# Eight sequences through a gated four-layer model: seams between causal layers and the order of a quantized feed-forward

## The edit

In the first layer of the stack the second of two consecutive normalizations is worked out from the first one's statistics (GpSimd takes both inverse deviations), and rows are normalized once with the product. The gate-bias products of that layer are issued after the routing products; those of the second layer after the first hidden products. Gathered token rows are awaited lane by lane. In the second layer the mean over a sequence is a product with a column of 1/T on TensorE, and the normalized rows are written straight to their place. In l3f the first half's rows are normalized and quantized within the attention before, the two halves are interleaved in 16 units (lane and 512 columns), the inner rows are scaled and rounded by ScalarE, and scaling and adding of the output are one instruction. All turning of this phase goes through one bank. The counts of idle products change. The diff, cut to its core, mostly added lines (the old TensorE order of l3f, and the small steps from largest value to scale, which stay on VectorE, are left out):

```diff
+        gate_bank, up_bank, turn_bank, down_bank = [bank[5], bank[0], bank[2]], [bank[6], bank[1], bank[3]], bank_bf[4], bank[7]
...
+        def turned_second(j, c):
+            return (bank_t[j][:, c * T:(c + 1) * T] if j < 3 else bank_t[2][:, (KC + c) * T:(KC + c + 1) * T])
+        def keep_second(act, p, it, g, b):
+            for j in range(LANES):
+                act.wait_ge(*p["turned"].at(it, 1, 3 if j == 2 else j))
+                for c in range(KC):
+                    last = act.activation(h2w[j][:, it, c * T:(c + 1) * T], turned_second(j, c), ACT.Identity,
                                           bias=b[:, c:c + 1], scale=g[:, c:c + 1])
                 last.then_inc(p["xT_ready"].sem, 1)
...
+            def rstds_twice(group):
+                of, n = slice(group * LANES, (group + 1) * LANES), 4 + 5 * group
+                a, b = tiny[:, 15, :], tiny[:, 18, :]
+                g.wait_ge(s_xrstd, use["f0"] + group + 1)
+                g.tensor_tensor(a, x_rstd[:, of], x_rstd[:, of], ALU.mult).then_inc(s_half, 1)
+                g.wait_ge(s_half, n + 1)
+                g.tensor_tensor(b, a, x_mv[:, :, 1], ALU.mult).then_inc(s_half, 1)
+                g.wait_ge(s_half, n + 2)
+                g.tensor_scalar(a, b, EPS, None, ALU.add).then_inc(s_half, 1)
+                g.wait_ge(s_half, n + 3)
+                g.tensor_tensor(b, a, minus_half[0:T, :], ALU.pow).then_inc(s_half, 1)
+                g.wait_ge(s_half, n + 4)
+                g.tensor_tensor(tiny[:, 16 + group, :], b, x_rstd[:, of], ALU.mult).then_inc(s_half, 1)
...
+            def relu_of(u):
+                act.wait_ge(*p["g_u_out"].at(0, 0, u))
+                act.activation(ga[u % 4], gate_bank[u % 3][0:T, :], ACT.Relu).then_inc(p["g_relu"].sem, 1)
+            def square_of(u):
+                act.wait_ge(*p["g_relu"].at(0, 0, u))
+                act.activation(ga[u % 4], ga[u % 4], ACT.Square).then_inc(p["g_sq"].sem, 1)
+            def round_rows(it, j):
+                if j % 2 == 0:
+                    act.wait_ge(*p["tiny_done"].at(0, 10 + 5 * it + 4))
+                act.activation(h_rows[it][j], h_rows[it][j], ACT.Identity, bias=round_col[0:T, :],
+                               scale=tinies[it][:, 12, j:j + 1]).then_inc(p["rounded"].sem, 1)
+            relu_of(0)
+            for u in range(1, 2 * UNITS):
+                if u == UNITS:
+                    square_of(u - 1)
+                relu_of(u)
+                if u != UNITS:
+                    square_of(u - 1)
+                if u in (UNITS + 1, UNITS + 2):
+                    round_rows(0, 2 * (u - UNITS) - 2)
+                    round_rows(0, 2 * (u - UNITS) - 1)
+            square_of(2 * UNITS - 1)
+            for j in range(LANES):
+                round_rows(1, j)
...
+            def turn_second(it):
+                p = p_f[1]
+                keep_busy(pe, bank_t[3], 14)
+                for j in range(LANES):
+                    pe.wait_ge(*p["normed"].at(0, NORM_A2 + it, j))
+                    for c in range(KC):
+                        last = pe.matmul(bank[7][:, j * KC + c:j * KC + c + 1], xn[j][:, c * P:(c + 1) * P],
+                                         tiny[:, 14, 0:1], start=True, stop=True)
+                last.then_inc(p["hmean_sum"].sem, 1)
+                for j in range(LANES):
+                    for c in range(KC):
+                        last = pe.transpose(turned_second(j, c), xn[j][:, c * P:(c + 1) * P], ident[0:T, 0:T])
+                    last.then_inc(p["turned"].sem, 1)
...
                 pe.wait_ge(*p["acc_kept"].at(1, 0, LANES - 1))
-                add_gate_bias(p, l, 0)
-
                 if l == 1:
                     items = ITERS * SEQ_ITEMS
+                    pe.wait_ge(*p["g_val"].at(1, 0, LANES - 1))
                     pair_hidden(0)
+                    add_gate_bias(p, l, 0)
                     for n in range(items):
...
-                add_gate_bias(p_f[0], 0, 1)
+                for i in range(ITERS):
+                    add_gate_bias(p_f[0], 0, i)
...
+            def turn_quantized(it):
+                p = p_l3f
+                if it:
+                    pe.wait_ge(*p["xq_ready"].at(0, 0, LANES - 1))
+                for j in range(LANES):
+                    pe.wait_ge(*p["quantized"].at(0, it, j))
+                    for c in range(KC):
+                        last = pe.transpose(turn_bank[:, (j * KC + c) * T:(j * KC + c + 1) * T],
+                                            qx[j][:, c * P:(c + 1) * P], ident_bf[0:T, 0:T])
+                    last.then_inc(p["turned"].sem, 1)
...
+                    turn_quantized(0)
...
+            def gate_up_of(u):
+                it, j, h = u // UNITS, u % UNITS // 2, u % 2
+                if h == 0:
+                    pe.wait_ge(*p["xq_ready"].at(it, 0, j))
+                if u >= 3:
+                    pe.wait_ge(*p["h_part"].at(0, 0, u - 3))
+                elif u:
+                    pe.wait_ge(*p_l3x["x_added"].at(ITERS - 1, 0, 2 * u - 1))
+                for dst, w in ((gate_bank[u % 3], w_tg), (up_bank[u % 3], w_tu)):
+                    last = matmuls(pe, dst[0:T, :], [(xqT[j][:, c, :], w[:, c, h * 512:(h + 1) * 512])
+                                                     for c in range(KC)])
+                last.then_inc(p["g_u_out"].sem, 1)
+            def turn_hidden(it, j):
+                if j:
+                    pe.wait_ge(*p["q2T_ready"].at(it, 0, j - 1))
+                else:
+                    pe.wait_ge(*(p["q2T_ready"].at(0, 0, LANES - 1) if it else p["xq_ready"].at(1, 0, LANES - 1)))
+                pe.wait_ge(*p["quantized"].at(0, 2 + it, j))
+                for c in range(8):
+                    last = pe.transpose(turn_bank[:, c * T:(c + 1) * T], hq[j][:, c * P:(c + 1) * P],
+                                        ident_bf[0:T, 0:T])
+                last.then_inc(p["q2_turned"].sem, 1)
+            def down_of(it, j):
+                if it or j:
+                    pe.wait_ge(*p["x_added"].at(it, 0, j - 1))
+                pe.wait_ge(*p["q2T_ready"].at(it, 0, j))
+                matmuls(pe, down_bank[0:T, 0:C], [(hqT[j][:, c, :], w_td[:, c, :]) for c in range(8)])\
+                    .then_inc(p["proj_out"].sem, 1)
             pe.wait_ge(s_tern, 9)
...
+            for u in range(UNITS):
+                gate_up_of(u)
+            pe.wait_ge(*p["xq_ready"].at(0, 0, LANES - 1))
+            keep_busy(pe, bank[4], 20)
+            turn_quantized(1)
+            for u in range(UNITS, UNITS + 3):
+                gate_up_of(u)
+            turn_hidden(0, 0)
+            gate_up_of(UNITS + 3)
+            gate_up_of(UNITS + 4)
+            down_of(0, 0)
+            turn_hidden(0, 1)
+            gate_up_of(UNITS + 5)
+            gate_up_of(UNITS + 6)
+            down_of(0, 1)
+            turn_hidden(0, 2)
+            gate_up_of(UNITS + 7)
+            down_of(0, 2)
+            turn_hidden(0, 3)
+            down_of(0, 3)
+            pe.wait_ge(*p["h_part"].at(0, 0, UNITS + 5))
+            keep_busy(pe, bank[0], 20)
+            for j in range(LANES):
+                turn_hidden(1, j)
+                if j:
+                    down_of(1, j - 1)
+            down_of(1, LANES - 1)
...
+            def add_tokens(it, j):
+                v.wait_ge(s_yg[j], TOP2 * (it + 1) * 16)
+                for k in range(TOP2):
...
+            def norm_twice(p, it, dst, lanes_of):
+                v.wait_ge(s_half, 4 + 5 * (it + 1))
+                for j in lanes_of:
+                    b = it * LANES + j
+                    v.tensor_scalar(dst[j], X[:, b, :], x_mean[:, b:b + 1], tiny[:, 16 + it, j:j + 1], ALU.subtract,
+                                    ALU.mult).then_inc(p["normed"].sem, 1)
...
+                    v.wait_ge(*p["hmean_sum"].at(it))
+                    for c in range(KC):
+                        last = v.tensor_scalar(hmean[:, 1, :, c], three(bank[7][:, 0:LANES * KC], LANES)[:, :, c],
+                                               normf[:, 6, c:c + 1],
+                                               normf[:, 7, c:c + 1], ALU.mult, ALU.add)
+                    last.then_inc(p["hmean_ready"].sem, 1)
...
+                    norm_twice(p, 0, xn, lanes_of)
+                    norm_once(p, 0, lanes_of)
+                    x_stats(v, use["f0"] + 1, 1)
+                    attend_vector(v, af[l], p, 0, {1: lambda: norm_twice(p, 1, y, (0, 1)), 2: lambda: norm_twice(p, 1, y, (2, 3)),
+                                                   4: lambda: norm_once(p, 1, (0, 1)), 5: lambda: norm_once(p, 1, (2, 3))})
...
+            def normalize_x(it):
+                x_norm(v, "l3f", p_l3f, it, lambda j: x_rows[it][j])
+            def largest_x(it):
+                for j in range(LANES):
+                    v.wait_ge(*p_l3f["normed"].at(it, 0, j))
+                    v.tensor_reduce(tinies[it][:, 0, j:j + 1], x_rows[it][j], AX_X, ALU.max, apply_absolute_value=True)\
```

(121 more changed lines are left out.)

321 lines of the change are left out of this document (131 added, 190 removed).

## The program it belongs to

```python
def _ffn_of_layer_2(x):                      # called on layernorm(x)
    for l in range(2):
        x = x + _attn(_ln(x, ln1_w[l], ln1_b[l]), ...)       # causal
        h = _ln(x, ln2_w[l], ln2_b[l])
        moe = _token_moe if l % 2 == 0 else _seq_moe         # _seq_moe gates by h.mean(axis=1)
        x = x + moe(h, ...)
    return x

def act_quant(x):
    scale = 127.0 / clip(max(abs(x), axis=-1), EPS)
    return clip(round(x * scale), -128.0, 127.0) / scale
...
g = bitlinear(x, w_gate)                     # act_quant(x) @ weight_quant(w).T
u = bitlinear(x, w_up)
h = square(relu(g)) * u                      # 1024 inner columns
return bitlinear(h, w_down)
```

## Baseline

| what | value |
|---|---|
| time, median of 3 runs | 1778.86 us (1778.26 to 1780.99) |
| the profiled execution's own time | 1784.46 us |
| its span in the profile | 1783.0 us |
| TensorE busy (PE) | 1638.3 us, 92% |
| VectorE busy (DVE) | 753.5 us, 42% |
| ScalarE busy (ACT) | 683.7 us, 38% |
| GpSimd busy (POOL) | 240.9 us, 14% |
| share of TensorE in the chain that ended last | 67% |

### Profiler output for the unedited kernel

One profiled execution on the slowest core, in us unless ns is written; L12 is line 12 of the kernel. 1 busy time (PEld: TensorE's weight loads), 2 busy tenths in 40 slices (PEclk: granted clock), 3 DMA queues, 4 the chain that ended last, 5 costly groups with the idle time before them and its releaser, 6 DMA issues.

```text
span 1783.0 us, 33294 instructions
## 1 busy us (share of the span) xinstructions
PE 1638.3 (92%) x12645; PEld 1352.7 (76%) x12645; DVE 753.5 (42%) x2673; ACT 683.7 (38%) x2168; POOL 240.9 (14%) x376
## 2 busy tenths in 40 slices
PE   7999989889999999998699978889999999999987
PEld 5787877688987777775488966768987777777765
DVE  2534454421026667753011137761124443444466
ACT  2614422322017666644123316643234442444322
POOL 2022100000001111111311123146000000000000
PEclk9999999899999999898599989979999999999988
DMA  9500011349310101300599810226930001000000
GB/s 314 188 1 2 1 39 35 107 152 302 53 45 7 51 2 56 115 1 1 195 330 314 276 38 22 96 76 197 296 129 1 1 1 36 1 1 1 1 1 21
DMA packets 103257, 156.45 MB, mean 88 GB/s; under 512 B 12231, under 2 KB 80959, under 8 KB 102535
## 3 DMA queue, kind: packets, MB, share of 16 engines
q1 hardware_dynamic: 97515, 143.53, 24.8%
q0 software_dynamic: 3552, 9.18, 1.5%
q10 hardware_dynamic: 2048, 1.84, 0.3%
HBM read 147.31 MB, written 11.67 MB: 89 GB/s over the span
## 4 chain that ended last, share of the span: by engine, by line
PE 67%; ACT 7%; DVE 6%; issue 3%; DMA 2%; POOL 1%; SPq 0%; DVEq 0%; ACTq 0%; POOLq 0%
PE psum L539 42%; PE psum L608 5%; PE psum L592 5%; ACT arena L809 4%; PE psum L632 4%; PE psum L886 3%; PE psum L508 2%; DMA moe_b<-in_moe_b 1%; POOL token_rows L1169 1%; PE psum L873 1%; PE psum L1610 1%; PE psum L1611 1%; PE psum L640 1%; ACT arena L532 1%; ACT arena L821 1%
## 5 line engine op out<-in xcount | busy, mean ns | idle before, releaser
L809 ACT ACTIVATE arena<-arena,rowmin 112x375 f32<-112x375 f32 (+1 forms) x584 | 292.9, 509 | 180.3 <-DVE rowmin L726 180.1
L539 PE MATMUL psum<-arena,region 128*128 128x112 f32 (+2 forms) x1920 | 322.8, 326 | 5.4 <-DMA arena<-in_ctxT 1.9
L539 PEld LDWEIGHTS psum<-arena,region 128*128 128x128 f32 x1920 | 261.1, 196 | 66.8 <-issue 3.9
L539 PE MATMUL psum<-region,arena 128*125 128x128 f32 (+5 forms) x1696 | 245.6, 297 | 10.1 <-DVE arena L2193 3.9
L539 PEld LDWEIGHTS psum<-region,arena 128*125 128x125 f32 (+2 forms) x1696 | 208.4, 184 | 46.3 <-issue 21.5
L608 PEld LDWEIGHTS psum<-identity,arena 112*125 112x125 f32 (+1 forms) x1240 | 143.2, 178 | 62.7 <-ACT arena L821 17.2
L608 PE MATMUL psum<-identity,arena 112*125 112x112 f32 (+1 forms) x1240 | 169.6, 280 | 18.2 <-ACT arena L821 5.1
L539 PE MATMUL psum<-arena 128*128 128x128 f32 (+4 forms) x896 | 140.3, 316 | 0.5 <-DMA moe_b<-in_moe_b 0.5
L539 PEld LDWEIGHTS psum<-arena 128*128 128x128 f32 (+2 forms) x896 | 126.1, 192 | 12.1 <-issue 1.6
L592 PE MATMUL psum<-arena 32*112 32x375 f32 (+3 forms) x912 | 134.1, 482 | 0.5 <-DVE arena L704 0.4
L508 PE MATMUL psum<-identity 128*128 128x128 f32 x936 | 118.6, 284 | 16.3 <-DMA token_rows<-arena,token_slots 13.4
(11 more groups left out here) (265 smaller groups left out, 1893.7 us busy)
## 6 DMA issues: line engine op xcount, KB each, us to landing
stream<-in_moe_w SPq DMA_DIRECT2D x36, 1024.0 KB, 7.4
arena<-in_moe_w SPq DMA_DIRECT2D x36, 1024.0 KB, 7.3
arena<-in_ctxT SPq DMA_DIRECT2D x32, 375.0 KB, 4.6
stream<-in_e_wg SPq DMA_DIRECT2D x8, 512.0 KB, 4.3
stream<-in_e_wu SPq DMA_DIRECT2D x8, 512.0 KB, 5.4
stream<-in_e_wd SPq DMA_DIRECT2D x8, 512.0 KB, 6.3
region<-in_e_wg SPq DMA_DIRECT2D x8, 512.0 KB, 7.5
region<-in_e_wu SPq DMA_DIRECT2D x8, 512.0 KB, 8.1
```

Source lines behind the costliest of these rows:

```text
L539: last = pe.matmul(dst, l, r, start=(i == 0), stop=(i == n - 1))
L809: last = act.activation(e, e, ACT.Exp, bias=rowmin[:, j, n:n + 1], scale=-1.0, accum_out=rowsum[:, j, h:h + 1])
```

## A guess before measuring

The prediction took the kernel to be bound by one chain through TensorE, which stands still at seams worked by VectorE or ScalarE. Savings 17 + 5 + 6 + 3 + 4 + 2 = 37 gave 1778.9 - 37 = 1742 us; range 1728 to 1757.

## Measured

Change in run time: -2.4%.

| | before | changed |
|---|---|---|
| median time | 1778.86 us | 1735.42 us (1732.70 to 1739.89, 4 runs) |
| ratio of the times | 1 | 0.9756, 95% interval 0.9733 to 0.9780 |
| span of the profiled execution | 1783.0 us | 1738.5 us |

The kernel became 43.4 us faster. The first part of the profile's page after gives the totals: TensorE is busy 35.7 us less (1638.3 before; 126 of its instructions of idle products are gone), VectorE 16.0 us less, ScalarE 7.5 us more. They don't say where the time went.

What follows compares the result with a forecast made beforehand.

Steps and rivals of the forecast that it cites:

- The tail: Quantized feed-forward at the end, 81 us in two successive halves: predicted to save 17 us, leaving a stage of 64.
- moving the scaling of the inner rows to ScalarE: Quantized feed-forward: counted as nothing; VectorE loses work, but its in-order queue waits for ScalarE's two squares and relus.
- the three overlaps: Quantized feed-forward: first half's normalization and quantization during attention 8.4 us, second half's between products 4, down projection and add 5.
- The entry of the decoder stack: From last gated add to attention's VectorE work, 11.1 us: both rstds ready beforehand leave about 6, 5 saved.
- The bias products ahead of the routing: First gate-bias products, 9.0 us ahead of the routing products: moved to where TensorE waits for routing, 6 us saved.
- Waiting for gathered rows lane by lane: Adds at 1056.31: adding tokens lane by lane brings them forward, 3 us saved.
- The mean on TensorE: Around the row at 1122.93: mean taken on TensorE, copies no longer awaited, 2 us in each half, 4 in the sum.
- the later bias of the second causal layer: Gate-bias products of that layer, issued later: 2 us saved.
- The strongest way to the other side: Tail's interleaved queues stall one another; tail grows 27 us, eating 20 saved elsewhere: 1786 us; chance of slower 0.04.

## Afterwards

### Why the prediction was right

Main cause: the quantized feed-forward at the end no longer runs its two halves one after the other. Its stage, from the last projection to the end of the span, went from 81.0 to 64.3 us. With the old feed-forward put back alone the kernel took 1750.8 us in place of 1735.4, and the stage 79.9 us. That is 15 to 18 of 43 us (18 beside the changed kernel's second set of runs, 1732.5). The rest are seams: 9 to 12 at the entry of the decoder stack, about 8 up to the last attention, where the shorter bias products carry 6 to 7, about 9 to 15 around the token experts, where no experiment separates the causes, and up to 2 in the second causal layer. The upper ends add up to more than 43, as the only profiled execution of the kernel before was 5.6 us above its median.

The predicted time, 1742 us (a saving of 37), was 6.6 us above the measured 1735.4, inside the range. It is right in where the time was lost; that the sum came so close is partly luck, as its largest term holds two errors that cancel. Its terms, one by one:

- The tail was to save 17 us and saved 16.7, but one step of it failed: that moving the scaling of the inner rows to ScalarE costs and brings nothing. With the scaling put back on VectorE and all else left changed, the stage took 56.9 us in place of 64.3 (62.8 to 64.4 in five traces) and the kernel 1723.6. So the rest of the change to this stage was worth 24.1 us (81.0 - 56.9), more than the 17.4 that I credited for the three overlaps, and the move to ScalarE gave 7.4 back. The two errors cancelled. What I had named, that VectorE's queue then waits for ScalarE, which has relus and squares to do first, is what happened; I didn't price it. By busy time the move looks right, since VectorE was busy for 57.4 of the old stage's 81.0 us and ScalarE for 17.9. But the first half's first scaling began 4.7 us after its scale was ready, behind two relus that waited for TensorE and a square, and another relu and square (1.0 us) stood between the second scaling and the third. VectorE stood still for 7.6 us in all (5.25 + 0.44 + 1.44 + 0.44) before its four quantizing operations, and TensorE behind it for 4.35 us, after which the granted clock was 0.78 for 18 us in place of 0.95.
  That ScalarE is the slower engine for this operation (1.13 us from start to start, VectorE 0.66) is not what cost: in the second half, where nothing stood ahead, scaling and quantizing took 5.4 us from the scales on, against 6.8 with both on VectorE (5.1 without the addition that stood ahead of them). Scaling on ScalarE ahead of the relus was not run, so that the place in the queue carries the whole 7.4 us is argued from these rows and not shown.
  The Trainium skill states both prices: "ScalarE: Activation LUTs", section "What ACT_TABLE_LOAD costs", gives 186 ns and 0.833 ns per element, 93 ns more for each pointer operand, and an overlap of 93 ns back to back, from which I estimate 1.13 us for 1024 elements with two pointers; the trace agrees (1.13 us). The Trainium skill's page "VectorE: DVE Perf Modes", section "What auto-detection actually checks", says that an operation with a single source runs in a two-port mode if source and destination are in SBUF, which by the same page is two elements per cycle; with the 0.96 GHz and the fixed term of about 150 cycles of that page I estimate 0.69 us, and the trace has 0.75 us for one scaling and 0.66 from start to start.
- The entry of the decoder stack was to save 5 us. Its waits gave that, 6 us; the stretch up to the first projection saved 10.6. With the old entry alone put back, that stretch was 9.2 us longer, of which 6.1 lay in the seam, and 2.6 some 28 us behind it, where TensorE's granted clock was 0.71 in place of 1.00; the kernel's median was 6.1 us higher, with overlapping intervals. What I left out is that time behind the seam. Each of these is one trace, and where the clock fell differs between them.
- The bias products ahead of the routing were to give 6 us. The routing started 8.7 us earlier relative to the last projection, but 6.2 us were saved by the end of the expert loop in the first of two traces of the changed kernel, where TensorE waited 4.9 us for the experts' weights, and 11.7 in the second, where it waited 1.0. Putting the products back, in their new form, cost 6.2 us at the routing and left the time at 1738.2 us, not separable from the changed kernel's. So how much of this gain is the order of the products stays open.
- Waiting for gathered rows lane by lane was to give 3 us and gave 2.3: from the last copied outputs to the first products of the next layer it is 21.7 us in place of 24.0. There 45 idle products ran from 1033.45 to 1046.16, while the rows were normalized at 1044.6, so that TensorE came 1.4 us late.
- The mean on TensorE and the later bias of the second causal layer were to give 4 + 2 us; the two stretches that hold them gave 1.9 (0.5 to 2.1 over the traces) and 8.4 (to 9.6). The undersized term is the bias: I counted its place, and what shortened it is its form, two wide identity products ahead of the wait in place of four narrow ones between the gate products. With the old form put back in the new place, the stretch from the layer's last projection to the end of the second set of bias products grew from 35.8 to 41.9 us, and the kernel took 1742.6 us.

The strongest way to the other side, that the interleaved queues stall one another until the tail grows, was seen at one of its joints (VectorE behind ScalarE, 7.4 us) and stayed far below the gain.

### What to carry to other kernels

Before moving an operation from a busy engine to an idle one, look at what will stand ahead of it in the receiver's queue and what those instructions wait for. Here operations of 1.13 us began 4.7 us late, because two relus ahead of them waited for TensorE; behind an empty queue the same operations kept up with VectorE (5.4 us against 6.8). Busy shares of a stage don't show this; the idle time in front of the next operation does. When a sum of terms comes out right, take it apart again, as two of them can be wrong by as much in opposite directions.

### What the runs showed of the hardware that was not expected

- One and the same kernel spread by 11 to 12 us over its sets of runs: the changed one from 1729.3 to 1740.8 us, the one before from 1775.5 to 1787.5. Two traces of the changed kernel differ by 6 us in the token expert stretch (282.1 and 276.1 us), with the waits for weights at 4.9 and 1.0 us.
- A short stop of TensorE cost beyond itself here: after standing still for 4.35 us at the tail's turn the granted clock was 0.78 in the next 18 us, against 0.95 where the stop was 1.67 us. All five traces with scaling on ScalarE and the new order agree: TensorE stood still there for 4.0 to 4.35 us, and its next 5 to 6 us went at a granted clock of 0.50, against 1.00 in the one with the short stop.
- 512-column identity products, issued together ahead of the wait, and short gate products behind them took 3.8 to 3.9 us of work per set of four outputs; the same sums as eight alternating 256-column products took 5.5 to 6.1 us and ended at the lower clock (1.13 us a product in place of 0.61).
